# The first pair's maxima products in pairs, into two PSUM banks, beside the experts' gate products

### What does this kernel compute?

```python
def attn(x, w_qkv, w_out):                 # x: [2, 2048, 256], 16 heads of 16
    q, k, v = split(x @ w_qkv.T); q, k = rope(q, k)
    probs = softmax(einsum('bhqd,bhkd->bhqk', q, k), axis=-1)
    return einsum('bhqk,bhkd->bhqd', probs, v).merge_heads() @ w_out.T

def expert(x, g, b, W1, b1, W2, b2, Wo, bo):   # 256 -> 1024 -> 256
    x = layernorm(x, g, b)
    x1 = x @ W1 + b1
    x2 = clip(x @ W2 + b2, -20, 20)
    return clip(clip(x1 * (x2 * sigmoid(x2)), -1e4, 1e4) @ Wo + bo, -1e4, 1e4)

def ffn(x, ...):                           # 8 experts, each token goes to 2 of them
    xf = layernorm(x, ln_g, ln_b)
    gate = softmax(top_k(xf @ router_w, 2))
    return sum(gate_e[:, None] * expert_e(xf) for e in range(8))

xn = layernorm(x)
out = x + attn(xn, w_qkv, w_out) + ffn(xn, ...)
```

### What does the change do?

Each place beside the experts now follows a gate group alone, and holds two maxima products: an even one (first batch) into bank 7 and the odd one after it (second batch) into bank 0, which otherwise holds the turned rows of the next block. There are 42 such places and the one for the maxima's own turn, in blocks 26 to 36 as before. Both products wait for DVE's reads of the two before. DVE reads both after the gate group's reads and before the `hidden` of the unit before. `turn_block`, the other user of bank 0, waits in these blocks for the read of the last product of the block.

```diff
--- before.py
+++ after.py
@@ -91,20 +91,20 @@
     return token_chunk(k // 4) // P + k % 4
 
 
-EARLY = 26
-EARLY_ROW = MAXMM + 8
-
-
-def early_use(t, j):
-
-
-
-    i = 2 * UNITS * (t - EARLY) + j
-    if i < 0 or i > MAXMM + 4 * LEAD:
+EARLY, EARLY_STEP = 26, 1
+EARLY_ROW = MAXMM // 2 + 4
+
+
+def early_use(t, u):
+
+
+
+    i = UNITS // EARLY_STEP * (t - EARLY) + u // EARLY_STEP
+    if i < 0 or u % EARLY_STEP or i > MAXMM // 2 + 2 * LEAD:
         return None, 0, 0
     if i == EARLY_ROW:
         return "R", 0, 0
-    return ("M", 0, i) if i < MAXMM else ("M", 1, i - MAXMM - (i > EARLY_ROW))
+    return ("M", 0, 2 * i) if i < MAXMM // 2 else ("M", 1, 2 * (i - MAXMM // 2 - (i > EARLY_ROW)))
 
 
 def ring_order():
@@ -904,6 +904,10 @@
             pe.wait_ge(s_zb[p], 16 * (half(t, p) + 1))
             if not isinstance(t, int) or t >= 1:
                 pe.wait_ge(s_hT, t)
+            if isinstance(t, int) and t > EARLY:
+                kind, n, e = early_use(t - 1, UNITS - EARLY_STEP)
+                if kind == "M":
+                    pe.wait_ge(s_mr, MAXMM * n + e + 2)
             for a in range(BH):
                 for c in range(DC):
                     ins = tp(bank[0][:, c * BLK + a * P:c * BLK + (a + 1) * P], zb[p][:, a, c * P:(c + 1) * P], ident)
@@ -920,18 +924,20 @@
             pe.wait_ge(s_mp, n + 1)
             tp(dst[0:2 * B * HT, 0:P], mparts.rearrange("p r j t -> p (r j t)"), ident).then_inc(s_rt, 1)
 
-        def beside(t, j):
-
-
-            kind, n, e = early_use(t, j)
+        def beside(t, u):
+
+
+
+            kind, n, e = early_use(t, u)
             if kind == "M":
-                if n > 0 and e == EARLY_ROW - MAXMM:
+                if n + e > 0:
+                    pe.wait_ge(s_mr, MAXMM * n + e)
+                if n > 0 and e == 2 * EARLY_ROW - MAXMM:
                     pe.wait_ge(s_rc, 1)
-                elif n + e > 0:
-                    pe.wait_ge(s_mr, MAXMM * n + e)
                 max_product(n, 0, e, bank[7])
+                max_product(n, 0, e + 1, bank[0])
             elif kind == "R":
-                pe.wait_ge(s_mr, EARLY_ROW)
+                pe.wait_ge(s_mr, 2 * EARLY_ROW)
                 turn_rows(0, bank[7])
 
         def up(t, p):
@@ -949,8 +955,8 @@
                             ins = mm(bk[:, i * BLK:(i + 1) * BLK], w_up[p][:, j * DC + c, h0:h0 + P], hT[p][:, c, :],
                                      start=(c == 0), stop=(c == DC - 1))
                     ins.then_inc(done, 1)
-                    if isinstance(t, int):
-                        beside(t, 2 * u + 1 - j)
+                    if isinstance(t, int) and j:
+                        beside(t, u)
 
         def down(t, p):
             pe.wait_ge(s_hid, UNITS * (t + 1))
@@ -1369,14 +1375,15 @@
                 dve.wait_ge(s_bias, 64 * n)
             V.tensor_copy(mrow[0:2 * B * HT, :], bank[held][0:2 * B * HT, 0:P]).then_inc(s_rc, 1)
 
-        def beside(t, j):
-
-
-            kind, n, e = early_use(t, j)
+        def beside(t, u):
+
+
+            kind, n, e = early_use(t, u)
             if kind == "M":
                 if n > 0 and e == 0:
                     minus_maxima(0)
                 max_read(n, e, 7)
+                max_read(n, e + 1, 0)
             elif kind == "R":
                 copy_rows(0, 7)
 
@@ -1388,15 +1395,11 @@
                 beside(t, 0)
             if ahead:
                 params(t + 1, 1 - p)
-            if isinstance(t, int):
-                beside(t, 1)
             for u in range(1, UNITS):
                 gate(t, p, u)
                 if isinstance(t, int):
-                    beside(t, 2 * u)
+                    beside(t, u)
                 hidden(t, p, u - 1)
-                if isinstance(t, int):
-                    beside(t, 2 * u + 1)
             hidden(t, p, UNITS - 1)
             if ahead and (not isinstance(t, int) or t >= 1):
                 block_out(t - 1, 1 - p)
```

### Where does the old version spend its time?

The page is one execution under the profiler, slowest core; times in us unless marked ns, Lnnn a source line. Parts: engine busy times, 40 slices in busy tenths (PEclk is TensorE's granted clock), DMA queues, the critical chain, the costliest instruction groups (busy, mean ns, idle before and its releaser), DMA issues.

```text
span 2521.5 us, 37243 instructions
## 1 busy us (share of the span) xinstructions
PE 2403.8 (95%) x13046; PEld 1369.6 (54%) x13046; DVE 1967.7 (78%) x3834; ACT 1230.9 (49%) x1507; POOL 298.6 (12%) x338
## 2 busy tenths in 40 slices
PE   5788999999999999999999999999999999999999
PEld 4547888888887777843333333333333333333335
DVE  6686765555556666589999999999999999999974
ACT  2631111111111111167777777777777777777773
POOL 1276740000000000000000000000000421440000
PEclk9898999999999999999999999999999999999999
DMA  7038895555553444301011101101130430441002
GB/s 266 28 134 307 305 253 175 175 175 175 175 175 118 154 138 150 105 5 26 1 26 26 23 4 27 26 1 26 26 89 5 60 47 14 60 60 18 9 2 67
DMA packets 136554, 230.49 MB, mean 91 GB/s; under 512 B 22465, under 2 KB 105313, under 8 KB 133217
## 3 DMA queue, kind: packets, MB, share of 16 engines
q1 hardware_dynamic: 115856, 190.52, 25.9%
q0 software_dynamic: 18176, 36.75, 6.1%
q10 hardware_dynamic: 2384, 1.40, 0.2%
HBM read 178.22 MB, written 49.88 MB: 90 GB/s over the span
## 4 chain that ended last, share of the span: by engine, by line
PE 78%; DVE 15%; issue 3%; POOL 2%; DMA 1%; ACT 0%; DVEq 0%; ACTq 0%; SPq 0%; POOLq 0%
PE bank L915 20%; PE bank L1027 19%; PE sc L949 16%; DVE r L1353 13%; PE bank L962 11%; PE bank L949 5%; PE sc L1012 2%; PE sc L833 1%; POOL slot_rows L529 1%; POOL slot_rows L535 1%; PE sc L909 1%; PE bank L1001 1%; PE sc L1080 1%; DMA r<-in_L_attn_x_dram 1%; PE bank L828 1%
## 5 line engine op out<-in xcount | busy, mean ns | idle before, releaser
L1353 DVE TENSOR_REDUCE r<-bank 128x1 f32<-128x512 f32 x2048 | 1282.1, 683 | 99.8 <-PE bank L915 96.3
L764 ACT ACTIVATE r<-sc 128x1024 f32<-128x1024 f32 x1024 | 992.2, 1021 | 404.6 <-PE sc L1012 402.9
L915 PE MATMUL bank<-turned 48*128 48x512 f32 x2048 | 735.3, 473 | 48.6 <-DVE r L1353 15.3
L915 PEld LDWEIGHTS bank<-turned 48*128 48x128 f32 x2048 | 292.2, 183 | 744.7 <-DVE r L1353 651.6
L1027 PE MATMUL bank<-r 128*17 128x512 f32 x4096 | 539.1, 598 | 0.1
L1012 PE MATMUL sc<-turned 50*128 50x512 f32 x2048 | 459.9, 403 | 2.1 <-ACT r L764 0.9
L741 ACT ACTIVATE r<-r 128x512 f32<-128x512 f32 x156 | 98.3, 630 | 717.4 <-DVE r L1314 717.4
L949 PE MATMUL sc<-r 128*128 128x256 f32 x1872 | 437.6, 384 | 2.6 <-issue 1.2
L949 PEld LDWEIGHTS sc<-r 128*128 128x128 f32 x1872 | 353.5, 191 | 63.0 <-issue 14.6
L1012 PEld LDWEIGHTS sc<-turned 50*128 50x128 f32 x2048 | 275.9, 186 | 21.4 <-ACT r L764 10.1
L962 PE MATMUL bank<-r 128*128 128x256 f32 x1248 | 275.8, 379 | 0.0
(11 more groups left out here) (162 smaller groups left out, 1113.1 us busy)
## 6 DMA issues: line engine op xcount, KB each, us to landing
r<-in_L_ffn_W_dram SPq DMA_DIRECT2D x78, 1024.0 KB, 6.9
r<-in_L_ffn_Wo_dram SPq DMA_DIRECT2D x39, 1024.0 KB, 5.4
turned<-qk_parts SPq DMA_DIRECT2D x168, 128.0 KB
slot_rows<-qk SPq DMA_DIRECT2D x13, 771.0 KB, 16.6
r<-slot_rows SPq DMA_DIRECT2D x39, 256.0 KB, 5.4
slot_out<-r SPq DMA_DIRECT2D x39, 256.0 KB, 2.2
qk_parts<-r POOLq DMA_DIRECT2D x32, 256.0 KB, 6.1
qk_parts<-qk POOLq DMA_DIRECT2D x32, 256.0 KB, 5.7
```

The source lines that it names most:

```text
L764: nc.scalar.activation(pexp[kt % 2][s], sc[s], ACT.Exp).then_inc(s_exp, 1)
L915: mm(dst, qT[p][r * HR:r * HR + SROWS, q0:q0 + P], kT[p][r * HR:r * HR + SROWS, k * 512:(k + 1) * 512], start=True, stop=True).then_inc(s_ ...
L1353: V.tensor_reduce(mx[:, r, t, k:k + 1], bank[held], AX_X, ALU.max).then_inc(s_mr, 1)
```

### How fast was the old version?

| | |
|---|---|
| time, median of 3 runs | 2521.38 us (2520.99 to 2526.2) |
| profiled execution: own time, span | 2523.32 us, 2521.5 us |
| PE busy | 2403.8 us (95%) |
| PE weight loads busy | 1369.6 us (54%) |
| DVE busy | 1967.7 us (78%) |
| ACT busy | 1230.9 us (49%) |
| granted TensorE clock | 0.991 of full speed |
| chain that ended last | PE 78%, DVE 15%, issue 3% |

### What was expected?

The prediction took PE to bound the kernel where the change acts: 26 us saved by pairing less 5 us of new waits gives 21 us, so 2521.4 - 21 = 2500.5 us, within 2495 to 2508.

### What happened to the run time?

Change in run time: -0.9%.

| | before | after |
|---|---|---|
| time, median | 2521.18 us (2519.66 to 2526.2, 4 runs) | 2500.69 us (2499.03 to 2504.52, 4 runs) |
| span of the profiled execution | 2521.5 us | 2500.2 us |
| PE busy | 2403.8 us | 2379.8 us |
| DVE busy | 1967.7 us | 1968.0 us |
| granted TensorE clock | 0.991 | 0.991 |

The ratio on record is 0.991, with a 95% interval of 0.9894 to 0.9926, so the change is faster. By the medians it is faster by 20.5 us. (The quotient of the two medians is 0.9919.

What follows compares the result with a forecast made beforehand.

Steps and rivals of the forecast that it cites:

- PE is the bound in these blocks, and a product standing alone costs 0.63 us: Blocks 26 to 36: PE never waits for DVE; a lone maxima product costs about 0.63 us including two changes of shape.
- A pair costs what one costs, so 42 products become free, 26 us: Adjacent products of two batches, on different partitions and banks, cost 0.63 us together; 42 of 84 become free, saving 26 us.
- The turn of the next block into bank 0 waits 0.5 us for DVE's second read, 5 us in all: Added wait: PE ready to turn at 916.7, DVE done about 917.2; 0.5 us in each of 10 or 11 blocks.
- DVE still fits into the shorter unit: DVE's other work per unit, about 3.8 us, fits into the shorter 4.1 us unit, so DVE should not become the bound.
- the slack that was forecast: DVE's slack per unit after the change, put at 0.3 us.
- The attention moves forward by all of it: Attention after these blocks has no fixed date of its own, so it moves forward by the whole 21 us.
- If the two products don't overlap, only one change of shape per pair is saved, 42 x 0.2 = 8 us: Strongest way to no gain: pairs save only 8 us; with DVE also holding PE, about 2524 us; no separate chance given.
- hold PE by 1 us a block: Part of the no-gain case: DVE falls behind and holds PE by 1 us in each block, time about 2524 us.

### Why was the prediction right, and where a step of it missed?

The main cause of the measured outcome: in the expert blocks PE is the bound, and two maxima products made back to back, on different partitions and into different banks, take PE's time of one. Made apart, each of the 84 cost 0.62 us; a pair costs 0.62 us in all. With the pairing alone undone (one product behind each group again, but both banks kept), the kernel took 0.9997 of the time before and a block 26.11 us, as before (26.13 us); with the change a block takes 24.23 us.

The sum in blocks. The stage took 306.64 us before. Twelve blocks without products would take 12 x 21.16 = 253.9 us, so the products, and the turn of the maxima among them, took 52.7 us, which is 84 x 0.62 us and a rest of 0.6 us. After the change 42 x 0.62 = 26.0 us are left of the products, the new wait adds 10 x 0.56 = 5.6 us, and the stage comes out at 285.99 us (the three make 285.5 us, which leaves a rest of 0.5 us, about that of before).

The steps one by one:

- *PE is the bound in these blocks, and a product standing alone costs 0.63 us.* Right: a block with eight products was 4.97 us longer than one without, 0.62 us a product.
- *A pair costs what one costs, so 42 products become free, 26 us.* Right, and shown alone: with the second product of each pair left out the stage was only 0.19 us shorter (285.80 against 285.99 us), about 5 ns a product. In the trace both products of a pair start in the same 10 ns and the next group 0.43 us later. The Trainium skill, page "TensorE: Matmul & The Clock Gate", section "Part 3: Packing small matmuls — row/col tiling", says that matmuls on different row groups of the array run concurrently, with starts about 4 ns apart. The 5 ns per product agree with it, and so does the trace, which cannot tell 4 ns from 0.
- *The turn of the next block into bank 0 waits 0.5 us for DVE's second read, 5 us in all.* Right in place and nearly in size: with the two banks swapped, so that the turn waits for the first read, a block was 0.56 us and the stage 5.55 us shorter (ratio to the kernel before 0.9882 against 0.991). The wait fell in ten blocks.
- *DVE still fits into the shorter unit.* Right: after the change DVE still idles 0.31 us in each of the last two units of a block before it reads the gate products, which is the slack that was forecast. With the swapped banks, at 23.67 us a block, the view of waits lists none of PE for DVE.
- *The attention moves forward by all of it.* Right: the stage lost 20.65 us and the median of the whole program 20.5 us. (2521.4 - 21 is 2500.4 and not 2500.5 us, a matter of rounding.)
- *If the two products don't overlap, only one change of shape per pair is saved, 42 x 0.2 = 8 us.* This term was mis-sized, and by a factor of two. Of the 0.63 us of a lone product it gave 0.2 us to what adjacency saves, which leaves 0.43 us to the product itself, as much as lies between its start and that of the next group. Paired on the same partitions, where they don't start together, a second product costs only 0.23 us. By that reading the product itself takes 0.23 us, and the two changes between it and the expert products about 0.4 us. Of the 0.62 us that a pair saves, about 0.39 us come from standing next to each other and 0.23 us from different partitions. So standing together alone saves 42 x 0.39 = 16 us and not 8 us. Had the overlap failed, the gain would still have been some 13 us with the wait at the turn taken off (the stage with both products of a pair on the same partitions took 293.31 us against 306.64 us; measured ratio 0.9957), and DVE did not hold PE by 1 us a block there. This did not touch the forecast, since only the total of 0.62 us went into it.

That term went wrong by counting the gap around a lone product as part of the product. The Trainium skill, page "TensorEngine Tiling (Array Packing)", section "Key Properties", says that changing the tiling mode, as opposed to the tile, drains TensorE. The rows fit such a rule: going from 128-partition products to a 48-partition one and back costs 0.4 us, while a second 48-partition product behind the first pays none of it. That a product of another kind stands between the groups does not cost this by itself. In the kernel before, the one product that turns the maxima into rows (line 921, 128 partitions, 128 columns) stands at such a place too:

```profile
982.15 1.89 PE L949 MATMUL sc<-r 128*128 128x256 f32 x8
983.87 0.27 PE L921 MATMUL bank<-cst,r 128*32 128x128 f32 x1
983.98 1.89 PE L949 MATMUL sc<-r 128*128 128x256 f32 x8
```

It starts 1.72 us after the group before it, which is the length of a group alone, and the next group starts 0.11 us behind it. So nothing like 0.4 us is paid around a product of 128 partitions. No run here told the 48 partitions apart from the 512 columns, so that the number of partitions is the reason stays unproven.

### What carries over to other kernels?

Where small products are slipped into a stream of full-size ones on a PE that never waits, count the changes between the kinds, not the products: put them back to back, and on different partitions if two are independent. Each product here fills a bank of 512 columns, so two at once also need two banks; nothing here was measured with one. When a second bank has to be borrowed for it, let the read that comes first free the bank that is needed first: the order of two bank numbers was worth another 5.5 us here, beside the 20.65 us of the change as made. And check on the timeline whether the engine that reads the results keeps up with the shorter period.

### What did the runs show of the hardware?

- A product of 48 partitions by 512 columns behind one on the same partitions adds 0.23 us, at a granted clock of 1.00 in this stage (2.4 GHz); on other partitions it adds about 5 ns. In both cases the two products write two banks.
- The same product alone between groups of 128-partition products costs 0.62 us, so about 0.4 us of it is the price of going there and back. I had put that at 0.2 us. A product of 128 partitions and 128 columns at such a place cost about 0.1 us.
- The listed duration of a product does not show this: it is 0.50 us alone and 0.50 us for each of two that start together, and the second of two on the same partitions is listed with 0.39 us while it adds 0.23 us. The distance between starts is what counts.
